# Attention with a residual on one chip: keys and queries of two pairs of tiles projected together, another order in the tail, and V buffers cleared in two parts

## The chip, the cores and the metric

The kernel runs on the 8 cores of one Trainium2 chip. Every core takes an eighth of the batch and none talks to another. The time is device microseconds of the slowest core.

## What is computed

```python
B, N, D = (512, 64, 128)
H, ATT = (8, 32)
Q = jnp.einsum('bnd,hdk->bhnk', x, W_Q)      # K and V alike
scores = jnp.einsum('bhnk,bhmk->bhnm', Q, K) * ATT ** -0.5
attn = jax.nn.softmax(scores, axis=-1)
ctx = jnp.einsum('bhnm,bhmk->bhnk', attn, V)
ctx = ctx.transpose(0, 2, 1, 3).reshape(B, N, H * ATT)
return jax.nn.relu(ctx + x @ W_res)
```

## The kernel before

A core has 64 batches of 64 rows, 32 tiles of 128 rows. Work goes by pairs of tiles (`PAIR`, 256 rows), 16 pairs, and each engine has its own list of instructions, written by hand, with a function `step(s)` for pair `s` and the pairs behind it. `LAST` is 15, `LAG` is 5. Nothing reorders the lists: an engine that waits holds up all that stands behind.

Products are made at float32 accuracy from a rounded part (`x_hi`, `w_hi`) and a rest (`x_lo`, `w_lo`): three products each (`three_products`, L273). A step holds these pieces for TensorE: half of the scores of pair `s` (`first_scores`), keys of pair `s + 1` (`project_keys`, 6 products of 256 columns), the other half (`second_scores`), queries of `s + 1` (`project_queries`, 6 more), V and residual of `s - 1` (`project_vr`, 6 products of 512 columns). From step 5 on, the context products of pair `s - 5` come first (`attend`). In steps 0 to 4 both halves of the scores stand together. `keep_busy` (L383) makes products of zeros that nobody reads.

VectorE takes the maxima of the scores (`maxima`), subtracts them (`shift`), turns 32 x 32 blocks (`turn_blocks`), and inverts sums and scales the context (`context`). All pairs share one pair of score banks in PSUM: `first_scores(s + 1)` waits for `scores_shifted` of pair `s`. ScalarE copies keys, queries (`copy_keys`, `copy_queries`) and V and residual (`copy_vr`) out of PSUM, takes the exponential, and applies relu (`finish`). `copy_vr(q)` waits until pair `q - 4` has been attended and added, since V and residual have four buffers. SyncE and GpSimd issue the DMAs that move the blocks of probabilities, pairs 0 to 13. Pairs 14 and 15 are turned by TensorE (`transpose`) and their exponential is `exp_turned_by_pe`. GpSimd also makes the rest of x (`rest_x`), splits the V and residual weights, clears the V buffers (`set_zeros`, L214) and adds the residual (`add_residual`).

## Time and profile before

| | |
|---|---|
| median of 3 runs | 110.42 us (109.27 to 111.21) |
| profiled execution | 110.56 us, span of its slowest core (3) 108.8 us |
| spans of the cores | 106.3 to 108.8 us |
| TensorE (PE) busy | 97.8 us, 90% of the span, 2370 products and 2370 weight loads |
| VectorE (DVE), ScalarE (ACT), GpSimd (POOL) busy | 78.1, 77.7, 58.1 us |
| chain that ended last | PE 82%, DVE 6%, issue 4%, DMA 3%, ACT 2% |
| DMA queue q8, instructions | 18 packets, 0.29 MB |

Busy shares are averages over the whole span. The chain goes back from the last instruction to whatever released it; "issue" in it is time in which the engine waited for nothing that the profile shows. Durations of products overlap, since products are pipelined: what one costs is read from start to start. A float32 product of scores or context is recorded as two.

### The profile page before, as it was taken

The numbers are of one execution on the slowest core, as the hardware profiler recorded it, in microseconds if no ns is written. First come the engines' busy times: TensorE is split into PE (matmuls) and PEld (weight loads), VectorE is DVE, ScalarE is ACT, GpSimd is POOL, SyncE is SP. The second block draws the span as 40 slices with busy tenths as digits, with TensorE's granted clock in tenths as the row PEclk, the third lists the DMA queues.
The fourth block names the chain that finished last, engine by engine and source line by source line (L and its number), as shares of the span: only waits on it lengthen the run. The fifth ranks groups of instructions, "written<-read, shape, count | busy, mean of one in ns | idle before, by whom it ended". The sixth has DMA issues, their size and how long they took to land.

```text
span 108.8 us, 5320 instructions; the slowest of 8 cores (106.3 to 108.8 us)
## 1 busy us (share of the span) xinstructions
PE 97.8 (90%) x2370; PEld 78.7 (72%) x2370; DVE 78.1 (72%) x101; ACT 77.7 (71%) x151; POOL 58.1 (53%) x92
## 2 busy tenths in 40 slices
PE   5799999999999999999999999999999979988300
PEld 2176868879788787878787878888888857867200
DVE  0560689898896888888897979797969650926930
ACT  4104165989889597979797979798888885994521
POOL 7701983277249339733974298429540954405800
PEclk9999999999999999999999999999999999999995
DMA  2789700027317412736273527273737272612391
GB/s 65 236 165 219 282 3 0 6 72 219 91 43 224 113 31 76 213 85 223 72 240 86 199 62 227 55 219 81 225 96 216 57 222 73 214 34 73 127 333 55
DMA packets 10135, 14.50 MB, mean 133 GB/s; under 512 B 2080, under 2 KB 6688, under 8 KB 9984
## 3 DMA queue, kind: packets, MB, share of 16 engines
q1 hardware_dynamic: 8480, 11.15, 34.1%
q0 software_dynamic: 1344, 2.76, 9.8%
q8 instruction: 18, 0.29, 1.1%
q10 hardware_dynamic: 288, 0.26, 0.7%
q14 instruction: 5, 0.04, 0.1%
HBM read 2.62 MB, written 4.19 MB: 63 GB/s over the span
## 4 chain that ended last, share of the span: by engine, by line
PE 82%; DVE 6%; issue 4%; DMA 3%; ACT 2%
PE kq_banks L280 25%; PE vr_banks L280 21%; PE score_banks L317 18%; PE ctx_banks L376 12%; PE ctx_banks L386 3%; DMA w_in<-w_t 3%; PE kq_banks L376 2%; ACT v_blocks L457 1%; DVE context_sb L587 1%; DVE shifted L567 1%; DVE w_hi L535 1%; DVE row_max L552 1%; PE score_banks L356 1%; ACT res_sb L459 1%; DVE inv_sum L581 0%
## 5 line engine op out<-in xcount | busy, mean ns | idle before, releaser
L457 ACT ACTIVATE v_blocks<-vr_banks 64x256 f32<-64x256 f32 x64 | 24.5, 383 | 11.6 <-PE vr_banks L280 11.0
L552 DVE TENSOR_REDUCE row_max<-score_banks 128x16 f32<-128x1024 f32 x16 | 19.6, 1224 | 13.2 <-PE score_banks L317 13.2
L249 POOL TENSOR_TENSOR out_sb<-res_sb,context_sb 128x512 f32<-128x512 f32 x15 | 19.2, 1285 | 14.6 <-DVE context_sb L587 14.3
L232 POOL TENSOR_TENSOR x_lo<-x_in,x_hi 128x256 fp32r<-128x256 f32 x15 | 11.0, 736 | 25.6 <-DVE x_hi L615 19.9
L167 POOL DMA_DIRECT2D probs_t<-probs x42 | 20.9, 505 | 3.3 <-ACT probs L468 3.3
L317 PE MATMUL score_banks<-kT,qT 32*64 32x64 f32 x1024 | 22.2, 223 | 0.5
L317 PEld LDWEIGHTS score_banks<-kT,qT 32*64 32x64 f32 x1024 | 17.8, 132 | 6.0 <-ACT qT L440 2.0
L280 PE MATMUL kq_banks<-x_hi,w_lo 128*128 128x256 f32 x60 | 20.4, 340 | 0.7 <-DVE w_lo L537 0.7
L376 PEld LDWEIGHTS ctx_banks<-v_blocks,probs_t 128*32 128x32 f32 x896 | 13.8, 110 | 7.6 <-issue 7.6
L376 PE MATMUL ctx_banks<-v_blocks,probs_t 128*32 128x66 f32 x896 | 16.1, 222 | 3.2 <-issue 3.2
L576 DVE STREAM_TRANSPOSE turned<-shifted 128x1024 f32<-128x1024 f32 x14 | 17.4, 1246 | 0.5
L280 PE MATMUL kq_banks<-x_lo,w_hi 128*128 128x256 f32 x60 | 17.6, 292 | 0.0
L561 DVE TENSOR_TENSOR shifted<-score_banks,row_max 128x1024 f32<-128x1024 f32 x14 | 17.1, 1224 | 0.5
L280 PE MATMUL kq_banks<-x_hi,w_hi 128*128 128x256 f32 x60 | 17.4, 290 | 0.0
L468 ACT ACTIVATE probs<-turned 128x1024 f32<-128x1024 f32 x14 | 14.7, 1050 | 0.7 <-DVE turned L576 0.7
L280 PEld LDWEIGHTS kq_banks<-x_hi,w_lo 128*128 128x128 f32 x60 | 11.8, 197 | 3.5 <-DVE w_lo L537 1.6
L280 PE MATMUL vr_banks<-w_lo,x_hi 128*128 128x512 f32 x32 | 12.8, 401 | 0.6 <-ACT res_sb L459 0.6
L440 ACT ACTIVATE qT<-kq_banks 128x512 f32<-128x512 f32 x15 | 9.0, 599 | 5.6 <-PE kq_banks L280 5.5
L280 PE MATMUL vr_banks<-w_hi,x_lo 128*128 128x512 f32 x32 | 12.6, 394 | 0.0
L280 PE MATMUL vr_banks<-w_hi,x_hi 128*128 128x512 f32 x32 | 12.5, 390 | 0.0
L280 PEld LDWEIGHTS kq_banks<-x_lo,w_hi 128*128 128x128 f32 x60 | 11.8, 197 | 0.1
L280 PEld LDWEIGHTS kq_banks<-x_hi,w_hi 128*128 128x128 f32 x60 | 11.9, 198 | 0.0
(51 smaller groups left out, 109.2 us busy)
## 6 DMA issues: line engine op xcount, KB each, us to landing
probs_t<-probs SPq DMA_DIRECT2D x70, 64.0 KB, 2.4
out<-out_sb SPq DMA_DIRECT2D x7, 512.0 KB, 3.2
probs_t<-probs POOLq DMA_DIRECT2D x42, 64.0 KB, 2.3
x_in<-x_t SPq DMA_DIRECT2D x1, 1024.0 KB, 10.8
x_in<-x_t SPq DMA_DIRECT2D x1, 512.0 KB, 8.7
w_in<-w_t SPq DMA_DIRECT2D x2, 128.0 KB, 3.1
x_in<-x_t SPq DMA_DIRECT2D x1, 256.0 KB, 4.3
w_in<-w_t SPq DMA_DIRECT2D x1, 256.0 KB, 6.2
```

What stands on the lines that cost most here:

```text
L167: eng.dma_start(probs_t[g % P_RING][to:to + BLOCK, n, :, :, :].rearrange("p u hp k -> p (u hp k)"), probs[g % 2][BLOCK * n:BLOCK * n + BLO ...
L232: nc.gpsimd.tensor_tensor(x_lo[:, c], x_in[:, c], x_hi[:, c].bitcast(fp32), ALU.subtract).then_inc(x_split, 1)
L249: nc.gpsimd.tensor_tensor(out_sb[i][:, u, :], res_sb[q % R_RING][:, :, :], context_sb[q % C_RING][:, :, :], ALU.add).then_inc(added, 1)
L280: last = nc.tensor.matmul(psum, stationary, moving, start=(n == 0), stop=(n == 2))
L317: last = nc.tensor.matmul(score[j][N * b:N * b + N, u, 2 * c + i, :], qT[q % 2][rows, c, tok], kT[q % 2][rows, c, tok], start=True, stop=True)
L376: last = nc.tensor.matmul(ctx_of(q)[BLOCK * n:BLOCK * n + BLOCK, u].rearrange("p (j hp) e -> p j hp e", j=2)[:, :, hp, :], probs_t[q // 2 ...
L440: nc.scalar.activation(qT[q % 2][:, :, :], query_psum(q), ACT.Copy).then_inc(queries_copied, 1)
L457: nc.scalar.activation(v_blocks[q % V_RING][64 * j:64 * j + 64, :, b, :, j, 0:ATT], v[:, :, j, :, :], ACT.Copy)
L468: nc.scalar.activation(probs[q // 2 % 2][:, :, u, :].rearrange("p c u k -> p c (u k)"), turned[q % 2][:, :, :], ACT.Exp, scale=SCALE).then ...
L552: nc.vector.tensor_reduce(out=row_max[q % 2][:, :], in_=score_banks[:, :].rearrange("p (h k) -> p h k", k=N), axis=AX.X, op=ALU.max).then_ ...
L561: last = nc.vector.tensor_tensor(shifted[q % 2][:, :].rearrange("p (kh h k) -> p h kh k", kh=2, h=2 * H), score_banks[:, :].rearrange("p ( ...
L576: nc.vector.transpose(turned[q % 2][:, :, :].rearrange("p c q -> p (c q)"), shifted[q % 2][:, :]).then_inc(turns_made, 1)
```

## The change

Keys and queries of pairs 0 and 1 stay as they were. From pair 2 on, two pairs form a group `g` (pairs 2g and 2g + 1), and its keys, then in the next step its queries, are made by 6 products of 512 columns, which fill both `kq_banks`. Group keys stand in even steps and group queries in odd ones, from step 0 to step 13. From step 5 on they stand between the halves of the scores, and nothing stands any more between the second half and V. Queries wait until ScalarE has copied the keys of the group. GpSimd and VectorE prepare x one pair earlier in their lists. The V buffers are cleared two before and two after the first x work.

In the tail V and residual of pairs 14 and 15 are made earlier (steps 14 and 15), pair 14 in `kq_banks`; context products use other banks and wait for other things; and ScalarE's copies of pair 15 stand ahead of the exponential of pair 14.

```diff
-        qT = [sb(f"qT{i}", [128, CHUNKS, PAIR]) for i in range(2)]
-        kT = [sb(f"kT{i}", [128, CHUNKS, PAIR]) for i in range(2)]
+        qT = [sb(f"qT{i}", [128, CHUNKS, 2 * PAIR]) for i in range(2)]
+        kT = [sb(f"kT{i}", [128, CHUNKS, 2 * PAIR]) for i in range(2)]
...
+        group_psum = kq_banks[:, :].rearrange("p (c n) -> p c n", c=CHUNKS)
+        def query_copies(q):
+            return q + 1 if q < 2 else q // 2 + 2
+        def vr_psum(q):
+            return (kq_banks if q == LAST - 1 else vr_banks)[:, :].rearrange("p (u n) -> p u n", u=2)
...
         def ctx_of(q):
-            banks = kq_banks if q in (LAST - 3, LAST - 1) else ctx_banks
+            banks = {LAST - 2: vr_banks, LAST: kq_banks}.get(q, ctx_banks)
...
@@ GpSimd @@
-                if s + 4 < PAIRS:
-                    rest_x(s + 4)
-            set_zeros()
+                if s == 0:
+                    rest_x(4)
+                if s + 5 < PAIRS:
+                    rest_x(s + 5)
+            set_zeros(v_blocks[:2])
             rest_x(1)
             rest_x(2)
+            rest_x(3)
             split_vr_weights()
+            set_zeros(v_blocks[2:])
             set_ones()
-            rest_x(3)
...
@@ TensorE @@
+            def project_group_keys(g):
+                pe.wait_ge(x_split, 2 * g + 1)
+                if g == 1:
+                    pe.wait_ge(first_keys_copied, 1)
+                    pe.wait_ge(queries_copied, 1)
+                else:
+                    pe.wait_ge(queries_copied, query_copies(2 * g - 1))
+                for c in range(CHUNKS):
+                    last = three_products(group_psum[:, c, :], slice(c * 128, c * 128 + 128), group_columns(g), False)
+                last.then_inc(keys_projected, 1)
+            def project_group_queries(g):
+                pe.wait_ge(group_keys_copied, g)
+                for c in range(CHUNKS):
+                    last = three_products(group_psum[:, c, :], slice(F + c * 128, F + c * 128 + 128),
+                                          group_columns(g), False)
+                last.then_inc(queries_projected, 1)
+            def project_group(s):
+                if s % 2 == 0:
+                    project_group_keys(s // 2 + 1)
+                else:
+                    project_group_queries(s // 2 + 1)
...
             def project_vr(q):
+                elif q == LAST - 1:
+                    pe.wait_ge(queries_copied, query_copies(LAST))
+                elif q == LAST:
+                    pe.wait_ge(vr_copied, q - 1)
...
             def attend(q):
-                if 1 <= q < LAST - 3:
-                    pe.wait_ge(scaled, q)
-                elif q == LAST - 3:
-                    pe.wait_ge(exped, LAST)
-                elif q > LAST - 3:
-                    pe.wait_ge(scaled, q - 1)
+                if q == LAST - 2:
+                    pe.wait_ge(vr_copied, PAIRS)
+                elif 1 <= q < LAST:
+                    pe.wait_ge(scaled, q if q < LAST - 1 else q - 1)
...
             def step(s):
-                if s < LAG:
+                if s < LAST:
+                    if s >= LAG:
+                        attend(s - LAG)
                     first_scores(s)
+                    if LAG <= s < LAST - 1:
+                        project_group(s)
                     second_scores(s)
                     if s == 0:
                         keep_busy(3)
-                    project_keys(s + 1)
-                    project_queries(s + 1)
-                    if s == 0:
-                        keep_busy(3)
-                    else:
+                        project_keys(1)
+                        project_queries(1)
+                    if s < LAG:
+                        project_group(s)
+                    if s > 0:
                         project_vr(s - 1)
-                elif s < LAST:
-                    attend(s - LAG)
-                    first_scores(s)
-                    project_keys(s + 1)
-                    second_scores(s)
-                    project_queries(s + 1)
-                    project_vr(s - 1)
+                    if s == LAST - 1:
+                        project_vr(s)
                 elif s == LAST:
+                    first_scores(s)
                     attend(LAST - 5)
-                    first_scores(s)
-                    project_vr(LAST - 1)
+                    project_vr(LAST)
                     attend(LAST - 4)
                     second_scores(s)
                     transpose(LAST - 1)
                 else:
-                    project_vr(LAST)
+                    attend(LAST - 3)
                     transpose(LAST)
-                    for q in (LAST - 3, LAST - 2, LAST - 1, LAST):
+                    for q in (LAST - 2, LAST - 1, LAST):
                         attend(q)
...
@@ ScalarE @@
                 if s == LAST:
+                    copy_vr(LAST - 1)
                     for q in CTX_PAIRS[s - 1]:
                         finish(q)
-                    copy_vr(LAST - 1)
+                    copy_vr(LAST)
...
-                if 1 <= s < LAST:
-                    copy_keys(s + 1)
-                    copy_queries(s + 1)
+                if s % 2 == 0 and 2 <= s < LAST - 1:
+                    copy_group_keys(s // 2 + 1)
+                elif s % 2 == 1 and s < LAST - 1:
+                    copy_group_queries(s // 2 + 1)
...
             round_x(2)
+            round_x(3)
             copy_keys(1)
             copy_queries(1)
-            round_x(3)
+            copy_group_keys(1)
```

How the lists stand, without any time:

TensorE in a step of the steady part (steps 5 to 13 read alike), before, from its first scores on (`kq_banks` is keys, then queries; here the queries are cut off behind their first product):

```order
L317 MATMUL score_banks<-kT,qT 64x64 x16
L280 MATMUL kq_banks<-x_hi,w_lo 128x256
L280 MATMUL kq_banks<-x_lo,w_hi 128x256
L280 MATMUL kq_banks<-x_hi,w_hi 128x256
L280 MATMUL kq_banks<-x_hi,w_lo 128x256
L280 MATMUL kq_banks<-x_lo,w_hi 128x256
L280 MATMUL kq_banks<-x_hi,w_hi 128x256
L317 MATMUL score_banks<-kT,qT 64x64 x16
L280 MATMUL kq_banks<-x_hi,w_lo 128x256
```

The same place now, from the first scores to the first product of V and residual:

```order
L354 MATMUL score_banks<-kT,qT 64x64 x16
L298 MATMUL kq_banks<-x_hi,w_lo 128x512
L298 MATMUL kq_banks<-x_lo,w_hi 128x512
L298 MATMUL kq_banks<-x_hi,w_hi 128x512
L298 MATMUL kq_banks<-x_hi,w_lo 128x512
L298 MATMUL kq_banks<-x_lo,w_hi 128x512
L298 MATMUL kq_banks<-x_hi,w_hi 128x512
L354 MATMUL score_banks<-kT,qT 64x64 x16
L298 MATMUL vr_banks<-w_lo,x_hi 128x512
```

Six products of 512 columns stand between the halves where six of 256 did, and V and residual follow the second half directly.

TensorE at the end of its list, before, from the products of V and residual of pair 15 on:

```order
L280 MATMUL vr_banks<-w_hi,x_lo 128x512
L280 MATMUL vr_banks<-w_hi,x_hi 128x512
L356 MATMUL score_banks<-identity,shifted 128x128 [waits scores_shifted]
L356 MATMUL score_banks<-identity,shifted 128x128 x7
L376 MATMUL kq_banks<-v_blocks,probs_t 32x2x33 [waits pool_moved0,exped,moved0,vr_copied]
L376 MATMUL kq_banks<-v_blocks,probs_t 32x2x33 x31
L376 MATMUL ctx_banks<-v_blocks,probs_t 32x2x33 [waits scaled,vr_copied]
L376 MATMUL ctx_banks<-v_blocks,probs_t 32x2x33 x31
L376 MATMUL kq_banks<-v_blocks,probs_t 32x2x33 [waits scaled,exped,vr_copied]
L376 MATMUL kq_banks<-v_blocks,probs_t 32x2x33 x31
L376 MATMUL ctx_banks<-v_blocks,probs_t 32x2x33 [waits scaled,exped,vr_copied]
L376 MATMUL ctx_banks<-v_blocks,probs_t 32x2x33 x31
```

And now, from the transposes of pair 14 on:

```order
L397 MATMUL kq_banks<-identity,shifted 128x128 [waits constants,vr_copied,scores_shifted]
L397 MATMUL kq_banks<-identity,shifted 128x128 x7
L414 MATMUL ctx_banks<-v_blocks,probs_t 32x2x33 [waits pool_moved0,scaled,moved0,vr_copied]
L414 MATMUL ctx_banks<-v_blocks,probs_t 32x2x33 x31
L397 MATMUL score_banks<-identity,shifted 128x128 [waits scores_shifted]
L397 MATMUL score_banks<-identity,shifted 128x128 x7
L414 MATMUL vr_banks<-v_blocks,probs_t 32x2x33 [waits vr_copied]
L414 MATMUL vr_banks<-v_blocks,probs_t 32x2x33 x31
L414 MATMUL ctx_banks<-v_blocks,probs_t 32x2x33 [waits scaled,exped,vr_copied]
L414 MATMUL ctx_banks<-v_blocks,probs_t 32x2x33 x31
L414 MATMUL kq_banks<-v_blocks,probs_t 32x2x33 [waits exped,vr_copied]
L414 MATMUL kq_banks<-v_blocks,probs_t 32x2x33 x31
```

V and residual of pair 15 are gone from here to an earlier place, context(12) goes ahead of the transposes of pair 15, and the first transpose now waits for `vr_copied`.

ScalarE in its step 15, before, from the copies of pair 13 on:

```order
L457 ACTIVATE v_blocks<-vr_banks 64x2x4x32 [waits added,attended,vr_projected]
L457 ACTIVATE v_blocks<-vr_banks 64x2x4x32 x3
L459 ACTIVATE res_sb<-vr_banks 128x512
L483 ACTIVATE out_sb<-out_sb 128x512 [waits added]
L457 ACTIVATE v_blocks<-vr_banks 64x2x4x32 [waits added,attended,vr_projected]
L457 ACTIVATE v_blocks<-vr_banks 64x2x4x32 x3
L459 ACTIVATE res_sb<-vr_banks 128x512
L474 ACTIVATE probs_t<-kq_banks 128x4x4x32 [waits transposed] x2
L483 ACTIVATE out_sb<-out_sb 128x512 [waits added]
```

And now:

```order
L502 ACTIVATE v_blocks<-vr_banks 64x2x4x32 [waits added,attended,vr_projected]
L502 ACTIVATE v_blocks<-vr_banks 64x2x4x32 x3
L504 ACTIVATE res_sb<-vr_banks 128x512
L502 ACTIVATE v_blocks<-kq_banks 64x2x4x32 [waits added,attended,vr_projected]
L502 ACTIVATE v_blocks<-kq_banks 64x2x4x32 x3
L504 ACTIVATE res_sb<-kq_banks 128x512
L528 ACTIVATE out_sb<-out_sb 128x512 [waits added]
L502 ACTIVATE v_blocks<-vr_banks 64x2x4x32 [waits added,attended,vr_projected]
L502 ACTIVATE v_blocks<-vr_banks 64x2x4x32 x3
L504 ACTIVATE res_sb<-vr_banks 128x512
L519 ACTIVATE probs_t<-kq_banks 128x4x4x32 [waits transposed] x2
```

The copies of pair 14 follow those of pair 13 at once, and those of pair 15 (the last rows of `v_blocks`) come ahead of the exponentials of pair 14.

## Rows read from the trace of the kernel before

**Rows 1.** Spans of the cores: us, mean granted TensorE clock.

```profile
core 3: 108.8 us, clock 0.986
...
core 7: 108.1 us, clock 0.989
```

**Rows 2.** Chain that ended last, core 3: start us, us, what.

```profile
13.93 0.66 PE ctx_banks L386 x3
...
54.36 1.07 PE ctx_banks L376 x64
55.43 0.62 PE score_banks L317 x32
...
58.49 1.37 PE vr_banks L280 x6
...
101.57 3.17 issue
...
106.18 0.42 ACT out_sb L488
```

**Rows 3.** Time line, core 3, TensorE, 57 to 60: start, us, engine, line, what.

```profile
57.51 0.38 PE L280 MATMUL kq_banks<-x_hi,w_lo 128*128 128x256 f32 x1
57.73 0.28 PE L280 MATMUL kq_banks<-x_lo,w_hi 128*128 128x256 f32 x1
57.85 0.28 PE L280 MATMUL kq_banks<-x_hi,w_hi 128*128 128x256 f32 x1
...
59.47 0.39 PE L280 MATMUL vr_banks<-w_hi,x_hi 128*128 128x512 f32 x1
59.79 1.14 PE L376 MATMUL ctx_banks<-v_blocks,probs_t 128*32 128x66 f32 x64
```

**Rows 4.** Time line, core 3, VectorE, 57 to 60.

```profile
57.65 1.23 DVE L552 TENSOR_REDUCE row_max<-score_banks 128x16 f32<-128x1024 f32 x1 [0.69 <-PE score_banks L317]
58.91 1.23 DVE L561 TENSOR_TENSOR shifted<-score_banks,row_max 128x1024 f32<-128x1024 f32 x1
```

**Rows 5.** Time line, core 3, VectorE, first weights.

```profile
3.91 1.13 DVE L535 CAST w_hi<-w_in 128x256 fp32r<-128x256 f32 x1 [2.70 <-DMA w_in<-w_t]
```

**Rows 6.** Time line, core 3, GpSimd, start.

```profile
0.81 4.08 POOL L216 MEMSET v_blocks<- 128x1056 f32 x4 [0.29 <-POOLq L662]
```

**Rows 7.** Time line, core 3, TensorE, start.

```profile
5.55 0.58 PE L280 MATMUL kq_banks<-x_hi,w_lo 128*128 128x256 f32 x1 [0.69 <-DVE w_lo L537]
...
6.48 0.41 PE L280 MATMUL kq_banks<-x_hi,w_lo 128*128 128x256 f32 x1
6.70 0.41 PE L280 MATMUL kq_banks<-x_lo,w_hi 128*128 128x256 f32 x1
...
10.27 1.47 PE L317 MATMUL score_banks<-kT,qT 32*64 32x64 f32 x64
```

**Rows 8.** Time line, core 0, VectorE, first weights.

```profile
3.77 0.29 DVE L535 CAST w_hi<-w_in 128x256 fp32r<-128x256 f32 x1 [2.56 <-DMA w_in<-w_t]
```

**Rows 9.** Time line, core 7, TensorE, first scores.

```profile
8.46 0.69 PE L317 MATMUL score_banks<-kT,qT 32*64 32x64 f32 x32 [0.24 <-ACT qT L440]
```

**Rows 10.** Time line, core 3, VectorE, step 14.

```profile
82.19 1.25 DVE L576 STREAM_TRANSPOSE turned<-shifted 128x1024 f32<-128x1024 f32 x1
...
83.62 0.69 DVE L587 TENSOR_TENSOR context_sb<-ctx_banks,inv_sum 128x512 f32<-128x512 f32 x1
```

**Rows 11.** Time line, core 3, GpSimd, step 15.

```profile
89.67 1.29 POOL L249 TENSOR_TENSOR out_sb<-res_sb,context_sb 128x512 f32<-128x512 f32 x1 [1.11 <-DVE context_sb L587]
```

**Rows 12.** Time line, core 3, ScalarE, tail.

```profile
91.37 1.57 ACT L457 ACTIVATE v_blocks<-vr_banks 64x256 f32<-64x256 f32 x4 [1.23 <-PE vr_banks L280]
...
93.64 1.09 ACT L474 ACTIVATE probs_t<-kq_banks 128x512 f32<-128x512 f32 x2
94.61 0.63 ACT L483 ACTIVATE out_sb<-out_sb 128x512 f32<-128x512 f32 x1
```

**Rows 13.** DMA queues, core 3, 101 to 103: packets, MB, share of 16 engines.

```profile
q8 instruction: 1, 0.02, 3.9%
```

54 lines of the change are left out of this document (29 added, 25 removed).

## The prediction

> **What bounds the kernel now.** I read the spans of the cores first [rows 1]: the slowest core, 3, took 108.8 us, and the profiled execution 110.56 us, so 1.76 us lie outside its span. The median of the runs is 110.42 us, 0.14 below the profiled one. All sums below are made on core 3's 108.8 us. Then the chain that ended last, from its start to its end [rows 2]. In the steady part a step of the pair loop is a closed row of TensorE pieces, with no wait in it: context products 1.07, half of the scores 0.62, keys 0.91, scores 0.62, queries 0.91, V and residual 1.37, together 5.50 us. So there TensorE is the bound. In the tail it is not: the chain changes between ScalarE, VectorE, GpSimd and TensorE, and holds 3.17 us of "issue" just ahead of the very last product, which waits for no semaphore [rows 2]. Then TensorE in order of time inside a step [rows 3], for what one product costs from start to start, since the records overlap; VectorE beside it [rows 4]; and the first ten microseconds of cores 3, 0 and 7 [rows 5 to 9].
>
> **The 512-column products.** The mean durations of the page (290 to 340 ns for 256 columns, 395 for 512) would promise 0.2 us for each pair that is fused, but those records overlap. From start to start two 256-column products stand 0.12 apart [rows 3], while six 512-column products take 1.37 to 1.39 us [rows 2], 0.23 each. Two small ones against one large one is 0.24 to 0.23: the columns set the pace, not the weight loads. What costs besides is the change-over: the first product behind scores takes 0.22 instead of 0.12, and the last one ahead of the context products 0.32 instead of 0.23 [rows 3], 0.1 each way. The new step has two such islands (keys or queries of a group, then V and residual) where the old one had two as well (keys, then queries with V and residual behind them). New step: 1.07 + 0.62 + (6 x 0.23 + 0.2 = 1.58) + 0.62 + (0.1 + 1.47) = 5.47 us, against 5.50. So the headline of the change is worth 0.03 us a step.
>
> **What takes the cover away.** Between the second half of the scores of one pair and the first half of the next there was queries, V and residual, and context: 3.3 us. Now there is V and residual and context, 2.64 us. In that time VectorE must take the maxima and shift, since the next scores overwrite the bank. It starts 0.07 behind the end of the scores, and from 57.65 to the end of the shift it is 2.49 us [rows 4]. The loop through VectorE is thus 0.05 (release) + 0.62 + 1.58 + 0.69 (the second half with its modelled end) + 0.07 + 2.49 = 5.50 us. It is longer than TensorE's 5.47 by a hair, so from step 5 on I expect VectorE to set a period of 5.50: no gain, no loss. In steps 1 to 4 the group's products stand behind both halves, cover is ample, and a step saves 0.04: 0.17 in all. Bounds for the nine steps 5 to 13: -0.3 (TensorE bound) to +0.9 (0.1 more a release). ScalarE's one copy of 1024 elements takes the place of two of 512; the exponential of the same width stands in the page at 1.05 us, the two copies at 0.60 each, so ScalarE gets no busier. GpSimd and VectorE now prepare x one step nearer to its use, yet still more than a step ahead: hidden. Step 0 grows: the group keys go in and three filler products go out. Six products with their change-over are 1.47, the filler is 0.66 in the chain [rows 2], 0.82 from start to start: +0.65. Sum up to the beginning of step 14: +0.65 - 0.17 = +0.5 us. What hides the new need for the third x tile pair in step 0 is that GpSimd reaches it about 1 us earlier than TensorE on core 3; on an early core there is hardly any slack (rival 4).
>
> **The start.** GpSimd clears four V buffers in 4.08 us, about 1.02 each [rows 6]. On core 3 VectorE's first cast of weights begins at 3.91, in the middle of the fourth, and takes 1.13 us [rows 5]; on core 0 it begins at 3.77 and takes 0.29 [rows 8]. So the cast ends when the clearing ends. On core 3 TensorE therefore stands idle for 0.69 us before its first product at 5.55, and then products of 256 columns come every 0.22 us, half pace, the lower level of 1.2 GHz; its first scores come at 10.27 [rows 7]. Core 7, whose TensorE had no such gap, has them at 8.46 [rows 9]. The change clears two buffers ahead of the x work, that is until about 2.9, and the others later: the cast finds nothing in its way. The Trainium skill (SBUF - State Buffer, section "SBUF: two separate sides") says that VectorE's two-port modes and GpSimd share a port pair under an exclusive lock, held for a whole instruction; the trace agrees, 1.13 against 0.29 us. I take 10.27 - 8.46 = 1.8 us off core 3. Bounds: 0, when its clock comes up late all the same, and 2.6, when it starts like core 0. Cores 7 and 0 gain nothing here.
>
> **The tail.** Let T be the start of step 14 (81.82 on core 3 before); the span's end is T + 26.98. Now V and residual of pairs 14 and 15 come earlier, but each ScalarE copy of them must wait for the residual sum of the pair four before. Worked forward: shift(13) ends T + 1.05; the transpose and the context work of VectorE up to the next maxima take 2.1, 1.43 from the transpose to the scaling and 0.6 for it [rows 10]; maxima 1.26 and shift 1.23 give T + 5.6; scores 0.62 and context(10) 1.14, T + 7.4; VectorE's reciprocal and scaling with releases, 1.2; GpSimd's sum 1.29 [rows 11], T + 9.9; the copies of pair 14, 2.2 [rows 12], T + 12.1; a finish 0.53; the copies of pair 15, 2.1; exponential of 14, 0.97; finish 0.53; exponential of 15, 0.97 [rows 12], T + 17.3. Then context(15), 1.0: T + 18.3. Without pauses the old kernel reaches its last product at T + 19.7, so the order of the tail is worth 1.4 us.
>
> **The pause before the last product.** TensorE's instructions come in blocks: 18 packets, 0.29 MB, are 16 KB or 256 instructions each. One of them is on its way at 101 to 103 [rows 13], inside the 3.17 us, and the waited-for product comes 1.5 us behind its end. Between this pause and the start of context(14) lie two context steps, 4 x 64 loads and products, exactly one block. So the next block is asked for when the last but one begins, needs 3 to 5 us, and two context steps take only 1.9. The new program has 87 products fewer (84 and the 3 fillers), hence 174 loads and products, and seven instructions fewer that only wait: 181. The last boundary moves from 3 or 4 instructions ahead of the end to about 79 ahead, in the middle of context(15); the one before it into the middle of context(13), at T + 15.2. Fetched in 3.1 to 4.9 us the last block is there at T + 18.3 to T + 20.1, needed at T + 17.7: a pause of 0.6 to 2.4, taken at 1.4. It is no longer behind everything: the last 40 products and VectorE's work on both halves (0.65 more than now) follow. End of the last product T + 19.7; end of the span 0.65 + 3.8 later, T + 24.2. Tail: 24.2 - 26.98 = -2.8 us, bounds -1.5 and -3.7. The Trainium skill (Runtime: NRT & Kernel Launch, section "Instruction fetch mechanics") says that crossing such a boundary is mostly hidden. The trace speaks against it here; by the page the pause would be nothing (rival 1).
>
> **Sum.** Core 3: 108.8 - 1.8 + 0.5 - 2.8 = 104.7. Core 7, which has no start to gain: 108.1 + 0.5 - 2.8 = 105.8, or 104.9 if it is spared the 0.9 us that it lost on core 3 on its way [rows 1, 7, 9]: 1.8 ahead at the first scores, 0.7 at the end. I take 105.3 for the slowest core; with 1.76 outside it 107.1 us. Chance 0.58, own range 106.0 to 108.2.
>
> **Rivals.** (1) The last block arrives in time and there is no pause: tail -3.6, 106.3 us. For it: blocks in the steady part never stop core 3. Against it: the last pause is there on all eight cores. 0.10. (2) The pause keeps its length at its new place and the clock of some core comes up late in spite of the free cast: no start gain, tail -1.5: 108.8 + 0.5 - 1.5 + 1.76 = 109.6 us. 0.15. (3) The loop through VectorE is longer than counted, 0.15 us a step over nine steps: +1.3, 108.4 us. For it: two engines that hand over to each other within 0.03 us. Against it: releases of 0.05 are steady. It would be as slow as before only from 0.4 a step. 0.11. (4) Slower: in step 0 the third x pair is late, and the filler that kept TensorE at work is gone. TensorE stands, falls to the lower level as core 3 did at the start, and loses up to 2.6 us again; with no start gain and the long pause, 109.6 + 2.6 = 112 us, with a 1.4 us pause 111. It decides from the point at which the x load lands later than it did before by more than about half a microsecond on the worst core. 0.06. That the fused products are themselves faster, as the page's means suggest, I give nothing.
>
> **How the numbers follow.** A change of 2% (2.2 us) is about what a measurement of this kernel tells from none. Below 108.2 lie the forecast and rival 1 and a piece of rival 3: 0.70. Between 108.2 and 112.6, rivals 2 and 3, and the upper edge of rival 4: 0.26. Above: 0.04. The range 105.4 to 109.4 takes in the bounds of start and tail.
>
> **What the profile will show.** Right: 512-column products 0.23 apart; VectorE named as releaser of the first scores in steps 5 to 13, period 5.50; first cast at 0.3 us on every core and no core with its first scores behind 8.6; one "issue" pause inside context(15), 1 to 2 us, none before the last product; copies of pair 14 released by GpSimd. Wrong: a period off 5.50 by over 0.1; a core at half pace beyond 8.5 us; a pause of over 3 us.

## The result

The changed kernel takes 111.06 us (median of 20 runs, 110.69 to 111.74), the kernel before in the same series 109.63 us (20 runs, 109.06 to 111.22). The ratio is 1.0118, with an interval of 1.0092 to 1.0145. The forecast was 107.1 us in a range of 105.4 to 109.4, so the time lies outside it and on the other side of no change: 1.2% slower, by 1.4 us. The kernel before read 110.32 to 110.46 us in the three later series; against those the changed kernel would be 0.5 to 0.7% slower. Medians are of all runs, while ratios leave out runs in a slower state (5 of the 10 of behind_old_tail, 3 of the 6 of best_pair_stores, at most 3 of 10 elsewhere).

The profiled execution after took 110.8 us, on a slowest core of 108.8 us; the one before took 110.56 us, with a slowest core of 108.8 us as well. Spans of the cores first, as in [rows 1]. All eight now lie within 1.3 us of each other (before, 2.5), since none starts late. TensorE's mean clock is lower than before on seven of them. Most of that is no loss: behind TensorE's last product the granted clock reads 0.50 until the end, and that stretch is now longer. Only on three cores does it fall while products are still to come: on 0 and 2 in the tail, and on 1 with the last 39 products, which take 1.18 us there and 0.79 on core 0.

```profile
core 0: 108.8 us, clock 0.963
...
core 5: 107.5 us, clock 0.980
```

The chain that ended last, core 0, one step and the end (start us, us, what), answers to [rows 2].

```profile
53.89 0.05 issue
53.94 0.69 PE score_banks L354 x32
54.63 1.59 PE kq_banks L298 x6
56.22 0.62 PE score_banks L354 x32
56.84 1.59 PE vr_banks L298 x6
58.43 1.07 PE ctx_banks L414 x64
59.50 0.04 issue
59.54 0.69 PE score_banks L354 x32
...
100.18 1.31 issue
...
104.07 0.42 ACT out_sb L533
```

From 53.94 to 59.54 a step takes 5.60 us. The chain stays on TensorE, yet each step now holds an "issue" of 0.05 us ahead of the first half of the scores, and that half takes 0.69 where the covered one takes 0.62, since nothing overlaps its beginning. The time line of TensorE beside it shows the columns' pace, 0.23 from start to start as in [rows 3]; that of VectorE answers to [rows 4].

```profile
57.34 0.40 PE L298 MATMUL vr_banks<-w_hi,x_hi 128*128 128x512 f32 x1
57.58 0.39 PE L298 MATMUL vr_banks<-w_lo,x_hi 128*128 128x512 f32 x1
...
59.54 0.69 PE L354 MATMUL score_banks<-kT,qT 32*64 32x64 f32 x32
```

```profile
56.91 1.23 DVE L599 TENSOR_REDUCE row_max<-score_banks 128x16 f32<-128x1024 f32 x1 [0.77 <-PE score_banks L354]
58.17 1.22 DVE L608 TENSOR_TENSOR shifted<-score_banks,row_max 128x1024 f32<-128x1024 f32 x1
```

The shift ends at 58.17 + 1.22 = 59.39, and the scores that it releases start at 59.54.

At the start, VectorE's first cast on core 0 (against [rows 5, 8]), and, on core 3, the third x pair: ScalarE waits for its load, and TensorE for GpSimd's part of it.

```profile
4.26 0.29 DVE L582 CAST w_hi<-w_in 128x256 fp32r<-128x256 f32 x1 [3.05 <-DMA w_in<-w_t]
```

```profile
10.01 0.73 ACT L489 ACTIVATE x_hi<-x_in 128x256 fp32r<-128x256 f32 x2 [2.08 <-DMA x_in<-x_t]
```

```profile
11.98 0.50 PE L298 MATMUL kq_banks<-x_hi,w_lo 128*128 128x512 f32 x1 [0.66 <-POOL x_lo L246]
```

The tail on core 0, ScalarE's copies of pair 14 and then TensorE's time line. Step 14 begins at T = 80.76.

```profile
90.84 1.57 ACT L502 ACTIVATE v_blocks<-kq_banks 64x256 f32<-64x256 f32 x4 [3.22 <-POOL out_sb L263]
92.42 0.60 ACT L504 ACTIVATE res_sb<-kq_banks 128x512 f32<-128x512 f32 x1
```

```profile
90.83 0.45 PE L354 MATMUL score_banks<-kT,qT 32*64 32x64 f32 x12
91.56 0.56 PE L354 MATMUL score_banks<-kT,qT 32*64 32x64 f32 x20 [0.29 <-issue]
93.11 1.20 PE L397 MATMUL kq_banks<-identity,shifted 128*128 128x128 f32 x8 [0.98 <-issue]
94.24 1.99 PE L414 MATMUL ctx_banks<-v_blocks,probs_t 128*32 128x66 f32 x64
96.16 1.64 PE L397 MATMUL score_banks<-identity,shifted 128*128 128x128 f32 x8
97.73 1.14 PE L414 MATMUL vr_banks<-v_blocks,probs_t 128*32 128x66 f32 x64
...
99.61 0.57 PE L414 MATMUL kq_banks<-v_blocks,probs_t 128*32 128x66 f32 x25
101.50 0.79 PE L414 MATMUL kq_banks<-v_blocks,probs_t 128*32 128x66 f32 x39 [1.31 <-issue]
```

Busy time by stretch (the columns are PE, PEld, DVE, ACT, POOL, then granted clock, DMA share and GB/s):

```profile
94.00:96.00 2.00, 2.00 (x66) 1.74 (x64) 0.65 (x1) 1.97 (x6) 0.00 (x0) 0.50 0.78 250
```

TensorE stood for 0.29 and 0.98 us, and then the granted clock is 0.50, the lower level of 1.2 GHz: the next 64 context products take 1.99 us where later ones take 1.14, and eight transposes 1.64 where 1.09 is their time at 2.4 GHz. So it is at this place on cores 0 and 2 alone. On core 3 TensorE stood for 1.60 us at the same place, and on the other five for 1.04 to 1.60, and the granted clock stayed at 1.00 (core 3):

```profile
94.19 1.06 PE L397 MATMUL kq_banks<-identity,shifted 128*128 128x128 f32 x8 [1.60 <-issue]
95.19 1.14 PE L414 MATMUL ctx_banks<-v_blocks,probs_t 128*32 128x66 f32 x64
```

The pause of a block of instructions is where it was forecast, inside context(15): 39 products, that is 78 loads and products, ahead of the end on every core, where about 79 had been counted, 1.31 us long on core 0 and 1.04 to 2.10 us over the cores. On cores 1, 3, 4 and 6 there is a second one of 0.30 to 0.92 us, one block earlier, inside context(13).

Last, ScalarE's last relu and the store behind it, after and then before (both core 0), and the time from issue to landing of that store.

```profile
104.07 0.42 ACT L533 ACTIVATE out_sb<-out_sb 128x256 f32<-128x256 f32 x1 [0.60 <-DVE out_sb L657]
104.51 0.35 ACTq L574 DMA_DIRECT2D out<-out_sb  x1
```

```profile
out<-out_sb ACTq DMA_DIRECT2D x1, 128.0 KB, 3.8
```

```profile
103.78 0.42 ACT L488 ACTIVATE out_sb<-out_sb 128x256 f32<-128x256 f32 x1 [1.84 <-DVE out_sb L610]
104.22 0.35 ACTq L527 DMA_DIRECT2D out<-out_sb  x1
```

```profile
out<-out_sb ACTq DMA_DIRECT2D x1, 128.0 KB, 2.0
```

The same 128 KB land 3.8 us behind their issue instead of 2.0. In the three microseconds around the store (the same columns as above; after, then before) the DMA engines' share is 1.10 after, that is full, and 0.59 before:

```profile
103.00:106.00 3.00, 0.00 (x0) 0.00 (x0) 0.97 (x4) 0.88 (x3) 0.00 (x0) 0.69 1.10 237
```

```profile
103.00:106.00 3.00, 0.00 (x0) 0.00 (x0) 0.71 (x2) 0.42 (x1) 0.00 (x0) 0.66 0.59 135
```

**Where the time went.** The table has the mean over the eight cores of each profiled execution, in us: the first scores; from there to the first context (step 5); one step of steps 5 to 13; the tail, from the beginning of step 14 (T, its first context product) to the end of the span; and inside the tail, behind T, the start of the last product, the issue of the last store, and how long that store took to land. The last column is the time outside the slowest core's span, averaged over the timed executions (20 of the changed kernel; before 1.73 to 1.74 in three series).

| kernel | first scores | to step 5 | a step | tail | last product | store issued | lands in | outside |
|---|---|---|---|---|---|---|---|---|
| before | 8.56 | 21.99 | 5.521 | 27.17 | 22.83 | 24.72 | 2.00 | 1.74 |
| after | 8.05 | 22.68 | 5.588 | 27.23 | 20.95 | 23.37 | 3.41 | 2.14 |
| group_behind | 8.34 | 22.73 | 5.415 | 27.66 | 21.36 | 23.86 | 3.32 | 2.12 |
| clear_in_parts | 8.08 | 22.33 | 5.509 | 27.27 | 22.89 | 24.78 | 2.04 | 1.73 |
| old_tail | 8.32 | 22.57 | 5.590 | 27.03 | 20.04 | 22.84 | 3.73 | 2.12 |
| five_buffers | 8.08 | 23.53 | 5.588 | 26.89 | 21.55 | 24.10 | 2.34 | 2.05 |
| later_x_behind | 8.19 | 22.36 | 5.588 | 27.07 | 20.84 | 23.30 | 3.34 | 2.18 |
| before_two_fewer | 8.84 | 22.00 | 5.510 | 27.07 | 20.00 | 23.52 | 3.09 | 1.91 |
| before_stores_out | 8.55 | 21.99 | 5.537 | 26.61 | 21.96 | 23.92 | 2.23 | 1.71 |
| two_fewer_stores_out | 8.80 | 22.00 | 5.510 | 26.36 | 20.03 | 23.57 | 2.33 | 1.90 |
| after_stores_out | 7.90 | 22.73 | 5.589 | 26.02 | 21.05 | 23.54 | 2.04 | 2.14 |
| two_fewer_pair_stores | 8.73 | 22.01 | 5.520 | 26.39 | 20.00 | 23.53 | 2.38 | 1.91 |
| behind_old_tail | 7.89 | 22.93 | 5.414 | 25.85 | 19.27 | 21.79 | 3.59 | 2.23 |
| best_pair_stores | 7.90 | 22.75 | 5.414 | 24.86 | 19.61 | 22.26 | 2.14 | 2.11 |

After less before: -0.5 (start) + 0.7 (to step 5) + 9 x 0.067 = +0.6 (steps) + 0.1 (tail) + 0.4 (outside) = +1.3 us, against 1.43 measured. The two come close partly by luck. The sum is one of means over the cores, of one execution each, and the time is that of the slowest core, which was 108.8 us in both executions: core 3 before started late (first scores at 10.27), and core 0 after has a tail of 28.04.

### The profile page after: what moved, and what is told of

Read it like the earlier page. It is cut to its first block, busy times and chain, and to the rows that moved or that the text cites. A ratio compares the mean times of both kernels' runs of the same rounds, so it can differ in the third digit from the quotient of the medians.

```text
span 108.8 us, 5117 instructions; the slowest of 8 cores (107.5 to 108.8 us)
## 1 busy us (share of the span) xinstructions
PE 96.9 (89%) x2283; PEld 73.4 (67%) x2283; DVE 77.4 (71%) x101; ACT 76.7 (71%) x137; POOL 58.2 (54%) x92
## 4 chain that ended last, share of the span: by engine, by line
PE 85%; issue 4%; DMA 3%; DVE 2%; ACT 1%
PE kq_banks L298 23%; PE vr_banks L298 22%; PE score_banks L354 20%; PE ctx_banks L414 14%; DMA w_in<-w_t 3%; PE score_banks L397 1%; PE ctx_banks L424 1%; PE kq_banks L397 1%; PE vr_banks L414 1%; DVE context_sb L647 1%; PE kq_banks L414 1%; ACT qT L474 1%; DVE out_sb L657 0%; DVE w_lo L584 0%; DVE inv_sum L642 0%
## 5 line engine op out<-in xcount | busy, mean ns | idle before, releaser
L502 ACT ACTIVATE v_blocks<-vr_banks 64x256 f32<-64x256 f32 x60 | 23.1, 384 | 10.6 <-PE vr_banks L298 9.3
L298 PE MATMUL kq_banks<-x_hi,w_lo 128*128 128x512 f32 (+1 forms) x32 | 13.9, 433 | 0.2 <-DVE w_lo L584 0.2
L298 PE MATMUL kq_banks<-x_lo,w_hi 128*128 128x512 f32 (+1 forms) x32 | 12.2, 382 | 0.0
L298 PE MATMUL kq_banks<-x_hi,w_hi 128*128 128x512 f32 (+1 forms) x32 | 12.1, 379 | 0.0
L298 PE MATMUL vr_banks<-w_hi,x_lo 128*128 128x512 f32 x30 | 11.8, 393 | 0.0
L298 PE MATMUL vr_banks<-w_hi,x_hi 128*128 128x512 f32 x30 | 11.7, 391 | 0.0
L528 ACT ACTIVATE out_sb<-out_sb 128x512 f32<-128x512 f32 x15 | 9.2, 618 | 2.4 <-POOL out_sb L263 2.4
L634 DVE TENSOR_TENSOR context_sb<-ctx_banks,inv_sum 128x512 f32<-128x512 f32 x14 | 9.7, 692 | 0.5
L504 ACT ACTIVATE res_sb<-vr_banks 128x512 f32<-128x512 f32 x15 | 9.0, 598 | 0.2
L485 ACT ACTIVATE qT<-kq_banks 128x1024 f32<-128x1024 f32 x7 | 7.1, 1016 | 1.2 <-PE kq_banks L298 1.0
```

Of the source, the lines that this page charges most:

```text
L298: last = nc.tensor.matmul(psum, stationary, moving, start=(n == 0), stop=(n == 2))
L502: nc.scalar.activation(v_blocks[q % V_RING][64 * j:64 * j + 64, :, b, :, j, 0:ATT], v[:, :, j, :, :], ACT.Copy)
L634: nc.vector.tensor_tensor(context_sb[q % C_RING][:, :, :].rearrange("p u (h k) -> p u h k", h=H), ctx_of(q)[:, :, :, 0:ATT], inv_sum[q % 2 ...
```

## The experiments

Each time is a median; each ratio is to the kernel before in the same series. The changed kernel was timed in the first series only, so its 1.0118 is compared with ratios of other series.

**group_behind: all of the group's products behind both halves of the scores.**

```diff
                     first_scores(s)
-                    if LAG <= s < LAST - 1:
-                        project_group(s)
                     second_scores(s)
 ...
-                    if s < LAG:
+                    if s < LAST - 1:
                         project_group(s)
```

> The changed kernel with the group's keys or queries behind both halves of the scores in steps 5 to 13 too, as they already stand in steps 0 to 4. Theory: the step of 5.60 us between step 5 and step 13 is the loop of the shared score banks through VectorE, since only V, residual and context are left to cover it. Then the step falls to TensorE's own sum, 4.35 (steps 1 to 4 of the changed kernel) + 1.07 = 5.42 us, nine steps gain 1.5 to 1.6 us, the first scores no longer wait for the shift, and the time is about 109.5 us. Rival: the 512-column products are dearer in their new place than counted; then the step stays at 5.5 to 5.6 us and the time at 111.

110.01 us, ratio 0.9914 [0.9867, 0.9960]. Against the changed kernel that is 2% by the ratios and 1.0 us by the times; 109.5 was expected. The chain of core 0:

```profile
53.73 0.67 PE score_banks L354 x32
54.39 0.04 issue
54.44 0.69 PE score_banks L354 x32
55.13 1.58 PE kq_banks L298 x6
56.71 1.36 PE vr_banks L298 x6
58.07 1.07 PE ctx_banks L414 x64
59.14 0.67 PE score_banks L354 x32
```

A step takes 5.41 us, and the scores follow the context products at once. The same products in another place take the wait for VectorE away: the loop through VectorE sets the changed kernel's period, and 9 x 0.173 = 1.56 us hang on it. In the executions that the ratios use, the mean span of the cores falls by as much, from 108.28 to 106.71 us.

**clear_in_parts: the kernel before, with only the V buffers cleared in two parts.**

```diff
-            set_zeros()
+            set_zeros(v_blocks[:2])
             rest_x(1)
 ...
             split_vr_weights()
+            set_zeros(v_blocks[2:])
```

> The kernel before with only the V buffers cleared in two parts, two ahead of the first x work and two behind the split of the V and residual weights. Theory: VectorE's first cast takes 0.3 us on every core, no core begins its scores later than about 8.7 us, the spread of the cores narrows from 106.3-108.8 to 106.3-107.3, and the time of the slowest core falls by 1 to 1.5 us, to 108.5 to 109.2. Rival: the late start of two cores in the profile of before was chance of the clock and not of the clearing; then the time stays at 109.6 to 110.

109.84 us, ratio 0.9952 [0.9923, 0.9982], where 108.5 to 109.2 us were expected. No core has its first scores behind 8.94 us (before, up to 10.27). But cores 0, 3 and 6 lose 0.6 to 1.3 us up to step 5. On core 6 ScalarE waits for the load of x pairs 2 and 3, as on core 3 of the changed kernel:

```profile
10.79 0.42 ACT L445 ACTIVATE x_hi<-x_in 128x256 fp32r<-128x256 f32 x1 [2.77 <-DMA x_in<-x_t]
```

ScalarE begins that conversion at 10.1 to 10.8 us on the three cores that lose, and at 8.1 on core 4, which loses nothing; core 7 starts first of all and finds the load there. So it is the load's landing that differs from core to core, and an early start only exposes it. The mean to step 5 rises by 0.34. The edit brings 0.5%, not 1.8 us.

**old_tail: the changed kernel with the tail of the kernel before** (TensorE's part of the edit; banks, waits and ScalarE's order go back as well).

```diff
+                    project_vr(LAST - 1)
                     ...
-                    attend(LAST - 3)
+                    project_vr(LAST)
                     ...
-                    for q in (LAST - 2, LAST - 1, LAST):
+                    for q in (LAST - 3, LAST - 2, LAST - 1, LAST):
```

> The changed kernel with the tail of before: V and residual of pairs 14 and 15, transposes, context products, their banks and waits, and ScalarE's copies in the old order; group products, start and clearing as changed. Theory: the new tail is what costs most, by TensorE's wait of 1 us for the copies of pair 14 and the lower pace after it, and by the stores that all come in the last microseconds: 1.5 to 2.5 us faster than the changed kernel, 109 us, and TensorE's clock back at 0.985. Rival: the tail is set by instruction blocks, which lie at the same counts here, and by the stores: within 0.5 us of the changed kernel.

111.16 us, ratio 1.0075 [1.0029, 1.0121]; the interval overlaps that of the changed kernel. The theory, 1.5 to 2.5 us faster, failed, and its rival, within 0.5 us, held. In the mean the old order of the tail loses nothing: its last product comes 0.9 us earlier than in the new one. The granted clock stays at 1.00 on all eight cores from 90 to 102 us, and its pauses ahead of context(15)'s last products are shorter (0.36 to 1.04 us on seven cores, 2.22 on core 3). The last store is issued 0.5 us earlier and lands 0.3 us later.

**before_two_fewer: the kernel before with two fillers fewer in step 0**, so that the last block of instructions begins four instructions later in the program, behind its end.

```diff
-                        keep_busy(3)
+                        keep_busy(1)
```

> The kernel before with two filler products fewer in step 0 (one in place of three ahead of the second scores), nothing else. Four instructions fewer on TensorE, so the last block boundary falls behind the last product. Theory (the pause of 2.3 to 3.2 us ahead of the last product is the fetch of one more block of instructions): the pause is gone on all eight cores, the last product comes straight after its neighbours, and the time falls by 1.5 to 3 us. The other pause, ahead of context(14), moves back by two products and stays. Rival (the pause belongs to the last product, or to transfers at the end): it stays where it is and the time is that of before.

109.90 us, ratio 0.9960 [0.9920, 1.0001], no gain that the interval can tell from none, where 1.5 to 3 us were expected. The "issue" ahead of the last product is gone on all eight cores, and the last product comes 2.8 us earlier. Only 0.1 us of that is left at the end (tail 27.17, 27.07). Core 0, ScalarE and then the store's landing:

```profile
102.66 0.42 ACT L488 ACTIVATE out_sb<-out_sb 128x256 f32<-128x256 f32 x1 [0.38 <-DVE out_sb L610]
103.10 0.35 ACTq L527 DMA_DIRECT2D out<-out_sb  x1
```

```profile
out<-out_sb ACTq DMA_DIRECT2D x1, 128.0 KB, 3.5
```

The table tells in two parts where 2.8 us go. The store is issued 1.2 us earlier, not 2.8, because VectorE now has context(14) and an addition of 1.08 us (beside GpSimd's) to do first. And it takes 1.1 us longer to land; the next runs ask whether earlier stores still under way are the reason.

**before_stores_out and two_fewer_stores_out**: the kernel before and before_two_fewer without the stores of pairs 10 to 13, whose output rows stay unwritten.

```diff
-                    if q % 2 == 1 and q < LAST:
+                    if q % 2 == 1 and q < LAST - 4:
                         store(2 * q - 2, GT, finished, q + 1)
```

> The kernel before, its stores of pairs 10 to 13 left out (two of 512 KB each a core; these output rows stay unwritten). Theory (the span ends with the drain of the last stores, at 200 to 350 GB/s a core, and the pause before the last product lies beside it): the last product comes where it did, about 22.9 us after the start of step 14, and the end 3.8 us behind it, so the span shrinks by only 0.3 to 0.8 us; the time is 0.3 to 0.8 us below that of before. Rival (stores do not matter): no change at all.

109.50 us, ratio 0.9936 [0.9895, 0.9978]. The tail is 0.56 us shorter, as expected, but not for the reason given. The last store lands no sooner (2.23 us, before 2.00). It is the last product that comes earlier, at T + 21.96 where 22.83 was to stay: the pause ahead of it is 1.25 to 1.79 us on the eight cores, before 2.34 to 3.17. On core 0, before and then without the stores:

```profile
102.33 0.24 PE L376 MATMUL ctx_banks<-v_blocks,probs_t 128*32 128x66 f32 x1 [2.89 <-issue]
```

```profile
101.96 0.24 PE L377 MATMUL ctx_banks<-v_blocks,probs_t 128*32 128x66 f32 x1 [1.79 <-issue]
```

So the block of instructions comes later when the stores of pairs 10 to 13 are written.

> The same stores left out of the kernel with two filler products fewer, whose last product has no pause ahead of it. Theory: with both the pause and the drain gone the end follows the last product, 19.9 us after the start of step 14, by 4 to 5 us instead of the 7.3 with the stores: the span ends at about 24.5 after the start of step 14 against 27.2, and the time falls by 2 to 3 us below before, 1.5 to 2.5 below the same kernel with its stores. Rival (the end is set by ScalarE and GpSimd and not by the stores): no more than 0.8 us below the same kernel with its stores.

109.48 us, ratio 0.9934 [0.9895, 0.9973]; tail 26.4 where 24.5 was expected. The expectation counted only the stores. Even with the pause and 1 MB of stores gone, 3.5 us pass between the last product and the issue of the last store: VectorE's work in order on context(14) and on both halves of context(15). The landing was cut, 3.09 to 2.33, and that is the 0.7 us that the tail lost. Between these two kernels, both without the stores, taking the pause away shortens the tail by 0.25 us and the time by nothing (109.50, 109.48).

**after_stores_out: the same four pairs' stores taken out of the changed kernel.**

> The changed kernel without the stores of pairs 10 to 13, 1 MB per core, so those output rows stay unwritten. In the changed kernel the last store, of 128 KB, lands 3.8 us behind its issue on core 0, in the kernel before 2.0 us, and in the kernel before without these stores 2.0 us too. If the changed kernel's end is held by the bytes that are still queued, the last store lands in about 2.0 us, the tail (27.2 us in the mean from the first scores of step 14 to the end) falls to 25.5, and the time by 1.6 us to 109.5. If it is held by TensorE's lower pace and the engines behind the last product, the tail stays within 0.4 us of 27.2 and the time within 0.5 of 111.

109.88 us, ratio 1.0012 [0.9970, 1.0054], 1.0% below the changed kernel's. The last store lands in 2.04 us instead of 3.41, and the tail falls by 1.2 us, to 26.0; 109.5 us and 25.5 were expected. So the stores account for the longer landing. They are not the whole of the forecast gain: without them in both kernels the new tail is 0.6 us shorter than the old one (26.02, 26.61), not 2.8.

**five_buffers: the changed kernel with five V and five residual buffers**, so that the copies of pair 14 need not wait.

```diff
-    V_RING, R_RING, C_RING, P_RING, O_RING = 4, 4, 4, 3, 3
+    V_RING, R_RING, C_RING, P_RING, O_RING = 5, 5, 4, 3, 3
```

> The changed kernel with five buffers for V and for the residual in place of four, so that ScalarE's copies of pair 14 need the residual sum of pair 9 and not of pair 10. Theory (TensorE's stand of about 1.3 us ahead of the transposes of pair 14 lets its clock fall, and the fall costs about 1.9 us of TensorE's time, but the end is the drain of the stores): TensorE no longer waits there, context(12) takes 1.1 us and not 1.9, the last product comes 1.5 to 3 us earlier after the start of step 14, and the time falls by less than 0.8 us. Rival (what the clock costs goes into the time in full): 1.5 us or more below the changed kernel, 109.5 us.

111.90 us over four runs, ratio 1.0170 [1.0100, 1.0239]. The last product was to come 1.5 to 3 us earlier; in the mean it comes 0.6 later behind T. The transposes and contexts come earlier and keep 2.4 GHz on core 0, but the block of instructions is no sooner there: on core 0 a pause of 0.96 us appears inside context(13), and that inside context(15) grows to 2.91 us. The way to step 5 is 0.85 us longer; on core 0 TensorE waits for GpSimd's part of x at 19.67, behind the longer clearing.

**later_x_behind: the changed kernel, the two last loads of x issued only when pairs 2 and 3 have landed.**

```diff
+                if i == 3:
+                    sp.wait_ge(x_loaded[2], 16)
                 sp.dma_start(x_in[:, a:b], x_t[:, a:b]).then_inc(x_loaded[i], 16)
```

> The changed kernel, with the two last loads of x (pairs 4 to 7 and 8 to 15, 1.5 MB) issued only when the load of pairs 2 and 3 has landed. In the changed kernel cores 3 and 5 waited for that load: it landed 7.8 us behind its issue, x_lo of pair 2 was late, and the first scores of step 5 came 23.9 and 23.1 us behind the first scores rather than 22.4. If the later loads take the bandwidth from it, all cores reach 22.4, and the time falls by 0.3 to 0.8 us to about 110.5. The rival is that all cores' loads together are slow anyway: then nothing changes, or pair 4 is late in its turn and the time rises by 0.5 us or more.

110.87 us, ratio 1.0111 [1.0075, 1.0148]. All eight cores reach step 5 at 22.35 to 22.39 us behind their first scores (changed kernel, up to 23.88). On core 3 ScalarE finds the pairs there, and makes three conversions in a row:

```profile
7.36 1.02 ACT L491 ACTIVATE x_hi<-x_in 128x256 fp32r<-128x256 f32 x3
```

So the wait of step 0 was for the later loads, which took part of the bandwidth. The time hardly moves all the same (110.5 was expected). Core 3, which gained 1.5 us here, has a tail of 28.7 us instead of 26.7, with the granted clock at 0.50 from 94 to 96 us, and ends last together with core 7.

**behind_old_tail: group_behind and old_tail together.**

> The changed kernel with the group's products behind both halves of the scores in every step and with the tail of before. Both single changes together: step 5.42 us as measured with the first alone, tail of 26.3 to 27.3 us as with the second alone. Theory (the two are independent, and the end of the tail is the drain of the stores in either order): 109.3 to 110.0 us, within 0.5 us of the kernel with the group's products behind both halves and the new tail. Rival (the new tail costs 1 us or more of its own): 108.5 to 109.0.

109.73 us, ratio 0.9857 [0.9808, 0.9905]; by the medians of all runs it is 0.7% below the kernel before. The last store is issued at T + 21.8, 1.6 us earlier than in the changed kernel, and lands in 3.6 us. The tail of 25.9 us is shorter than with either change alone (27.7 and 27.0), so the two are not independent in this profile; why stays open.

**two_fewer_pair_stores and best_pair_stores**: before_two_fewer and behind_old_tail, with pairs 10 to 13 each stored when its pair is finished.

```diff
-                    if q % 2 == 1 and q < LAST:
+                    if LAST - 5 <= q < LAST - 1:
+                        store(2 * q, 2, finished, q + 1)
+                    elif q % 2 == 1 and q < LAST:
                         store(2 * q - 2, GT, finished, q + 1)
```

> The kernel before with two fillers fewer (no pause ahead of the last product), and with pairs 10 to 13 each stored when its pair is finished rather than two pairs together; all of the output is written. With two fillers fewer alone, the last relu came 1.7 us earlier on core 0 (22.95 us behind the start of step 14 against 24.6), but the last store then took 3.5 us rather than 2.0, since the stores ahead of it were still under way. If the bytes hold the end, storing pair 12 some 1.2 us before pair 13 is finished lets 0.25 MB go in a stretch where nothing was sent, the last store lands in 2.3 to 2.8 us, and the time is 0.8 to 1.2 us below that run: 108.7 to 109.1. If they do not, it stays at 109.9.

109.33 us, ratio 0.9949 [0.9913, 0.9986], above the expected 108.7 to 109.1 and no different from before_two_fewer within the intervals, though the tail is 0.7 us shorter and the store lands in 2.4 us rather than 3.1: in that profile the late cores 5 and 6 (first scores behind 10.1 us) ended among the last.

> The fastest so far (group's products behind both halves, the tail of the kernel before, the start of the changed one; 109.73 us), with pairs 10 to 13 each stored when its pair is finished. By the bytes the last store lands in 2.5 rather than 3.4 us and the time falls by 0.8 us to 108.9; if the bytes do not hold the end, 109.7.

108.26 us, ratio 0.9803 [0.9706, 0.9901] over few runs (6 in all); the interval overlaps that of behind_old_tail, but the mean tail falls from 25.9 to 24.9 us, and the last store lands in 2.14 us instead of 3.59 (2.5 was expected). The two are the fastest versions, ahead of both kernels.

## Why the prediction was wrong

**The step that failed is the end of the tail: "End of the last product T + 19.7; end of the span 0.65 + 3.8 later, T + 24.2".** The term was -2.8 us, bounds -1.5 to -3.7; in the mean over the cores it measured +0.1. Two things in it were wrong, each worth about half.

First, the distance from the last product to the end. It measured 6.05 us from the end of that product (the table, less the 0.23 us of the product), where 4.45 was forecast. The 0.65 for VectorE's work was about right: the store is issued 2.4 us behind the last product's start, before 1.9. The 3.8 was carried over from the kernel before, and with it a landing of 2.0 us; the landing measured 3.41, a term that the forecast put at nothing. In the kernel before, the pause lies just ahead of the last product, VectorE works off what is waiting in it, and the last store meets DMA engines that are 0.59 busy. after_stores_out shows that the 1.4 us of landing come from the stores of pairs 10 to 13. before_two_fewer shows the carried distance to be wrong with nothing else changed: the 3.17 us of "issue" in the chain [rows 2] were worth 0.1 us of the tail. A chain shows what was waited for last, and not what is late next. The Trainium skill (DMA: Bandwidth & Descriptors, section "Anatomy of one DMA — SWDGE (gpsimd) path") gives, for DMAs issued by GpSimd, a fixed part of about 2.0 us, most of it the receipt of the write, and the bytes at 436 GB/s on top; for 128 KB that makes 2.3 us, an estimate from these figures of the Trainium skill. The stores here are issued by ScalarE and land in a little less, 2.00 us before and 2.04 in after_stores_out. The 3.41 after is above either.

Second, the last product ended at T + 21.2 in the mean, not T + 19.7. The waits up to pair 14's copies were forecast well: done at T + 12.1, and here 92.42 + 0.60 is T + 12.3, with GpSimd as the releaser. On cores 5 and 7 TensorE also comes to the last block boundary at T + 18.0, where 17.7 was forecast. On the others it comes there at T + 18.5 to T + 19.4. On cores 1, 3, 4 and 6 that is the second pause, inside context(13), which the forecast left out though it had counted the boundary there. On cores 0 and 2 it is the granted clock at 0.50: on core 0 0.85 us for one context and 0.55 for a set of transposes. At the last boundary the pause was 1.6 us in the mean against 1.4. The fall of the clock did not cost its 1.4 us at the end: the last 39 products start at T + 20.6 on cores 0 and 2 and at T + 20.3 on the other six, whose pauses are all longer.

The order of the tail itself was counted as 1.4 us. old_tail, with the same group products and the old order, has its last product 0.9 us earlier, so no run shows this gain. That the last product moved from T + 22.8 to T + 21.0 goes with the moved block boundary: it comes at T + 20.0 both in old_tail and in before_two_fewer.

**The loop** was the right mechanism with a size off. 5.50 was counted and 5.59 measured, against 5.506 before on core 3: +0.74 us over nine steps, inside the bounds of -0.3 to +0.9. The step is 0.62 + 1.59 + 0.69 + 0.07 = 2.97 to the maxima, 2.48 for maxima and shift, and 0.15 from the end of the shift to the first product, where I had put 0.05. Rival 3 (+0.15 a step) came at a little over half its price. TensorE's own sum, 5.47 in the forecast, measured 5.41 in group_behind. "Two engines that hand over to each other within 0.03 us" was the warning: the forecast took the equality as no cost.

**The start** went nearly as described: the first cast takes 0.29 us on every core, and the latest first scores come at 8.71 us, where 8.6 was the sign. Core 3 gained 2.6 us and core 6 2.0, but they were the only late ones, and the others set the time next. clear_in_parts alone brings 0.5%. Part goes back by step 5 on cores where the load of the third x pair lands late. One reading stays an inference: on core 3 before, products came at half pace, which the forecast called the lower level, but the profile's granted clock reads 1.00 there.

**Step 0** grew by 0.37 us on the undisturbed cores (22.36 against 21.99), as +0.65 - 0.17 had it roughly. The late load of rival 4 came too, on cores 3, 5 and 7, by up to 1.5 us and without a fall of the clock; later_x_behind takes all of it away. It was not the cause of the slower time. Rival 1 (no pause) and rival 2 (a clock late at the start) did not come: the pause is there, and no core starts late.

**Outside the span** 1.76 us were carried over; 2.14 are measured, 0.4 us, over a quarter of the loss and in no term of the forecast. The kernels group themselves: 1.71 to 1.74 with the program of before, 1.90 to 1.91 with two fillers fewer, 2.05 to 2.23 for all those made from the changed one. What in the program sets it stays open.

**What remains.** The first scores' gain, the steps and step 0 are shown by runs that move one thing each. The late landing is shown by after_stores_out. What the lower clock costs at the end is not settled: cores 0 and 2 have tails 0.9 us longer than the mean of the others, but 0.6 of that is their last store's landing, and five_buffers, meant to take the fall away, moved the instruction pauses at the same time. Why the clock fell there on these two cores alone, with stands no longer than elsewhere, no run shows.

## What to carry to other kernels

A stall just ahead of the end is worth what is late next: before counting it, list the bytes still to be stored and each engine's queue at that point, and see whether the last store found the DMA engines free. When two loops come out equal, the longer one has the hand-over on top: count the release from the records (here 0.15 us) and put the forecast there. Work that is moved to cover less can be worth more than its own saving: the same fused products make the kernel 1 to 2% faster when they stand behind both halves of the scores.

## What the runs showed of the hardware

- While the last stores are written, core 0's DMA engines are full at 237 GB/s (after, 103 to 106 us); while x is loaded they reach 350 GB/s in one slice of the profile. The last 128 KB then need 2.9 to 3.9 us, against 1.7 to 2.2 in the kernel before and 1.7 to 2.3 in after_stores_out.
- Loads of x take bandwidth from each other: 256 KB issued ahead of 1.5 MB kept ScalarE waiting 2.1 us on core 3, and not when all cores held the 1.5 MB back. Whether a core's own loads or those of the others did it, the run does not tell.
- The time outside the cores' spans depends on the program: 1.71 to 2.23 us.
- A program four instructions shorter on TensorE has no pause ahead of its last product, where one of 2.3 to 3.2 us stood on all eight cores. Pauses one block apart on core 1 of the changed kernel have 127 recorded products between them, with as many weight loads.
- Stores in flight lengthen that pause: 2.8 us in the mean with the stores of pairs 10 to 13, 1.5 without.
- A stand of 1.60 us of TensorE left the granted clock at 1.00 on cores 3 and 7; stands of 0.98 and 1.43 us were followed by 0.50 on cores 0 and 2.
